# Node stages of a four-layer graph network, reworked to run on tiles two at a time

**Trace summary.** The page is one execution under the profiler, slowest core; times in us unless marked ns, Lnnn a source line. Parts: engine busy times, 40 slices in busy tenths (PEclk is TensorE's granted clock), DMA queues, the critical chain, the costliest instruction groups (busy, mean ns, idle before and its releaser), DMA issues. The chain is left out here.

```text
span 9318.5 us, 112711 instructions
## 1 busy us (share of the span) xinstructions
PE 5342.7 (57%) x17403; PEld 3566.6 (38%) x17404; DVE 5992.1 (64%) x11869; ACT 3369.0 (36%) x10505; POOL 5971.7 (64%) x5944
## 2 busy tenths in 40 slices
PE   0023155555576766577756655565757775577772
PEld 0011044444333332344435434444644443444441
DVE  9989344444699999666667744444356665655556
ACT  0001033332344444688852200000168886133331
POOL 4787777775688887677751157775067775177772
PEclk9999977776677777777768777777877776677775
DMA  1011133334100000445550023333045554244544
GB/s 30 1 15 33 51 104 105 105 105 87 37 11 12 11 11 7 123 133 132 132 100 20 28 83 105 104 105 81 24 113 132 132 132 101 79 131 130 130 130 93
DMA packets 396569, 744.27 MB, mean 80 GB/s; under 512 B 136784, under 2 KB 217696, under 8 KB 395808
## 3 DMA queue, kind: packets, MB, share of 16 engines
q0 software_dynamic: 254432, 564.71, 24.3%
q1 hardware_dynamic: 142016, 178.33, 6.8%
HBM read 685.83 MB, written 56.81 MB: 80 GB/s over the span
## 5 line engine op out<-in xcount | busy, mean ns | idle before, releaser
L689 POOL DMA_INDIRECT pass_g<-tab,pass_stage x3328 | 3166.6, 952 | 1187.0 <-issue 1011.6
L710 PE MATMUL pass_agg<-pass_msg,pass_oh 128*128 128x260 f32 (+2 forms) x6656 | 2525.7, 546 | 796.9 <-ACT pass_msg L659 429.1
L760 DVE TENSOR_TENSOR acc<-acc,pass_agg 128x260 f32 (+2 forms) x4160 | 1762.5, 424 | 1561.2 <-PE pass_agg L710 1138.1
L710 PEld LDWEIGHTS pass_agg<-pass_msg,pass_oh 128*128 128x128 f32 x6656 | 1717.6, 274 | 1481.9 <-ACT pass_msg L659 508.0
L659 ACT ACTIVATE pass_msg<-pass_g,pass_msg 128x64 f32<-128x64 f32 (+1 forms) x7488 | 1954.0, 351 | 10.2
L161 POOL DMA_INDIRECT by_dst<-mamba_spay,mamba_sidx x782 | 1014.8, 1298 | 255.3 <-issue 227.9
L199 POOL DMA_INDIRECT by_src<-place_spay,place_sidx x782 | 829.7, 1061 | 310.7 <-issue 237.6
L689 POOL DMA_INDIRECT pass_g<-table,pass_stage x832 | 788.9, 948 | 269.5 <-issue 253.3
L710 PE MATMUL pass_agg<-pass_g,pass_oh 128*128 128x258 f32 x1664 | 611.0, 545 | 480.6 <-DMA pass_g<-tab,pass_stage 427.0
L698 PE MATMUL pass_ed<-pass_edb,pass_ohT 128*128 x2520 | 340.9, 185 | 776.2 <-issue 677.7
L1157 PE MATMUL mamba_pY<-mamba_hC,ident 128*128 128x448 f32 x896 | 540.9, 740 | 353.7 <-DVE mamba_hC L1447 353.5
(11 more groups left out here) (317 smaller groups left out, 6550.2 us busy)
## 6 DMA issues: line engine op xcount, KB each, us to landing
pass_row<-local_rows SPq DMA_DIRECT2D x318, 256.0 KB
pass_g<-tab,pass_stage POOLq DMA_INDIRECT x3328
pass_g<-table,pass_stage POOLq DMA_INDIRECT x832
tab<-node_row SPq DMA_DIRECT2D x14, 910.0 KB, 4.6
by_src<-place_spay,place_sidx POOLq DMA_INDIRECT x782, 2.1
by_dst<-mamba_spay,mamba_sidx POOLq DMA_INDIRECT x782
node_hin<-tab SPq DMA_DIRECT2D x7, 910.0 KB
tab<-node_row SPq DMA_DIRECT2D x7, 899.5 KB, 5.2
```

Source lines behind the costliest of these rows:

```text
L689: pool.indirect_dma_start(out=g[:, k, j, 0:gw], out_offset=None, in_=table, in_offset=bass.IndirectOffsetOnAxis(ap=stage[:, k, j:j + 1], a ...
L710: pe.matmul(p_agg[j % 4][:, 0:mw], oh[:, k, j, :], msg[:, k % MD, j, 0:mw], start=True, stop=True).then_inc(agg, 1)
L760: dve.tensor_tensor(acc[:, tid, 0:mw], acc[:, tid, 0:mw], p_agg[j % 4][:, 0:mw], ALU.add).then_inc(added, 1)
```

**Timings so far.**

| what | value |
|---|---|
| time, median of 3 | 9315.58 us (9315.19 to 9318.26) |
| the profiled execution | 9320.21 us, span 9318.5 us |
| busy over the span | PE 5342.7, DVE 5992.1, ACT 3369.0, POOL 5971.7 us |
| granted TensorE clock, mean | 0.771 |
| layer 0's node stage: from one group's root on ScalarE to the next | 20.7 us (2293.72 to 2314.46) |
| layer 2's node stage, the same | 41.7 us (6519.17 to 6560.85), up to 43.9 us |
| layer 3's middle, the same | 27.1 us (7928.22 to 7955.31) |
| layer 3's end, the same | 17.4 us (9223.33 to 9240.78) |

**Reference program.**

```python
x = ln(x + gcn(x, W0))                    # layer 0: sum over edges of weight * (x @ W0)[src]
x = ln(x + gps(x))                        # layer 1: 4-head attention, a state-space scan, a feed-forward
# layer 2 (SAGE): mean of the neighbours
h = concatenate((x, segment_sum(x[src], dst) / maximum(counts, 1)), axis=1)
x = ln(x + h @ W_left + b_left + x @ W_right)
# layer 3: two attention layers with a loop edge on the first 2500 nodes
def gat(x, W, a_src, a_dst, b, heads):
    h = x @ W
    w = exp(leaky_relu(es[src] + ed[dst], 0.2) - m[dst])      # es, ed: h dotted with a_src, a_dst by head
    return segment_sum(h[src] * w, dst) / segment_sum(w, dst) + b
x = ln(x + gat(relu(ln(gat(x, W1, ..., 4)) * g + b), W2, ..., 1))
```

**Change tried.**

`Projection` becomes `Product`: two tiles at a time (sub-groups of 2, 2, 2 and 1 tiles), with two output buffers and one or two for the transposes; the attention columns stand in the same weight tile (`wide`, 264 or 258 columns), the result goes to `acc` itself, and the table is stored from there. The node stages of layers 0, 2 and 3 are written on it. In layer 3, the accumulator of a pass starts from the node's own row times its own weight in place of zero, so that `own_edge` and its fetches fall away; in the middle stage gain, shift and relu move into ScalarE's evacuation, and in the last the scaling moves to ScalarE. The SAGE layer's product of x, and its bias, run two tiles at a time during pass 2 (`SageBeside`); its mean is scaled after the product. `b2` is added to `xr` at the start of pass 3.

```diff
+SUBS = [(g, g * G + lo, min(2, G - lo)) for g in range(NG) for lo in range(0, G, 2)]
+NQ = len(SUBS)
+PER = NQ // NG
+AW = D + 2 * HEADS
+class Product:
...
+    def turn(self, pe, q, src):
+        r = len(self.p_turn)
+        if q >= r:
+            pe.wait_ge(self.moved, q - r + 1)
+        _, lo, n = SUBS[q]
+        for i in range(n):
             for k in range(KD):
+                last = pe.transpose(self.p_turn[q % r][:, i, k, :], src[:, lo + i, k * P:(k + 1) * P], self.c.ident[:, :])
+        last.then_inc(self.turned, 1)
+    def move(self, act, q, gain=None, shift=None):
...
+        if gain is None:
+            last = act.activation(self.xT[q % 2][:, :, 0:n, :], p[:, 0:n, :, :].rearrange("p i k n -> p k i n"), ACT.Copy)
+        else:
+            for k in range(KD):
+                last = act.activation(self.xT[q % 2][:, k, 0:n, :], p[:, 0:n, k, :], ACT.Relu, scale=gain[:, k:k + 1], bias=shift[:, k:k + 1])
+        last.then_inc(self.moved, 1)
+    def make(self, pe, q, weight):
+        pe.wait_ge(self.moved, q + 1)
+        if q >= 2:
+            pe.wait_ge(self.taken, q - 1)
+        for i in range(SUBS[q][2]):
+            for k in range(KD):
+                last = pe.matmul(self.out[q % 2][:, i, 0:self.w], self.xT[q % 2][:, k, i, :], weight[:, k, :], start=k == 0, stop=k == KD - 1)
         last.then_inc(self.made, 1)
+    def take(self, act, q, rows):
+        _, lo, n = SUBS[q]
+        act.wait_ge(self.made, q + 1)
+        act.activation(rows[:, lo:lo + n, 0:self.w], self.out[q % 2][:, 0:n, 0:self.w], ACT.Copy).then_inc(self.taken, 1)
...
 # layer0_nodes (the middle stage of layer 3 has the same order)
+                turn(0)
+                for q in range(NQ):
+                    if q % PER != PER - 1:
+                        turn(q + 1)
+                    proj.make(pe, q, wide)
+                    if q % PER == PER - 1 and q + 1 < NQ:
+                        turn(q + 1)
...
 # layer2_nodes
+                for q in range(PER):
+                    sage.turn(pe, q, acc)
+                    sage.make(pe, q, wl)
+                for q in range(NQ):
+                    if q + PER < NQ:
+                        sage.turn(pe, q + PER, acc)
+                    if q % PER == 0:
+                        pe.wait_ge(y_set, q // PER + 1)
+                    proj.turn(pe, q, xr)
+                    if q + PER < NQ:
+                        sage.make(pe, q + PER, wl)
+                    proj.make(pe, q, wide)
...
+                        for i in range(n):
+                            last = dve.scalar_tensor_tensor(xr[:, lo + i, :], sage.out[q % 2][:, i, :], rcnt[:, lo + i, :], xr[:, lo + i, :],
+                                                            ALU.mult, ALU.add)
...
 # layer3_middle, VectorE
+                    link(dve.tensor_tensor(by_head, by_head, bc(rden[:, at, :], 3, HC), ALU.mult))
+                    link(dve.tensor_tensor(s, s, bc(b_sb[:, :], 1, G), ALU.add))
                     grp.stats(link, s, var)
+                    grp.scale(link, g + 1, s, s, var, rooted)
...
 # layer3_end, ScalarE and VectorE
+                    for i in range(G):
+                        x = xr[:, g * G + i, :]
+                        act.activation(x, x, ACT.Identity, scale=rstd[:, g % 2, i:i + 1], bias=bias[:, g % 2, i:i + 1]).then_inc(y_set, 1)
...
+                    for t in range(g * G, (g + 1) * G):
+                        dve.scalar_tensor_tensor(xr[:, t, :], acc[:, t, 0:D], rden[:, t, :], xr[:, t, :], ALU.mult, ALU.add).then_inc(chain, 1)
+                        link.n += 1
+                    dve.wait_ge(chain, link.n)
+                    if g:
+                        center(g - 1)
+                    grp.stats(link, xr[:, at, :], var)
...
 # edge_pass, VectorE's set-up
-                dve.memset(acc[:, :, 0:mw], 0.0).then_inc(zeroed, 1)
+                if own is None:
+                    dve.memset(acc[:, :, 0:mw], 0.0).then_inc(zeroed, 1)
+                else:
+                    dve.memset(acc[:, :, gw:AW], 0.0).then_inc(zeroed, 1)
+                    own_rows = acc[:, :, 0:D].rearrange("p t (h c) -> p t h c", h=heads)
+                    dve.tensor_copy(acc[:, :, D:gw], own[:, :, :]).then_inc(zeroed, 1)
+                    dve.tensor_tensor(own_rows, own_rows, bc(own[:, :, :], 3, hw), ALU.mult).then_inc(zeroed, 1)
+                if bias is not None:
+                    dve.wait_ge(b_got, 16)
+                    dve.tensor_tensor(bias[0][:, :, :], bias[0][:, :, :], bc(b_row[:, :], 1, T), ALU.add).then_inc(zeroed, 1)
...
 # edge_pass, TensorE's loop; one round of the side product to four batches
+                with pe.Fori(1, last_it) as it:
                     for k in range(DEEP):
                         slot(k, it * DEEP + k)
+                        if side is not None and k == 0:
+                            side.turn(pe, it)
+                        if side is not None and k == 2:
+                            side.make(pe, it)
...
+class SageBeside:
...
+    def make(self, pe, it, n=2):
+        wait_alone(pe, self.passed, self.moved, it)
+        wait_alone(pe, self.passed, self.added, it)
+        for i in range(n):
+            for k in range(KD):
+                pe.matmul(self.p_y[:, i, :], self.xT[:, k, i, :], self.wl[:, k, :], start=k == 0, stop=False)
+            last = pe.matmul(self.p_y[:, i, :], self.c.ones[0:1, 0:P], self.b[:, :], start=False, stop=True)
+        last.then_inc(self.made, 1)
+    def add(self, dve, it, n=2):
+        wait_alone(dve, self.passed, self.made, it)
+        x = self.tiles(it, n)
+        dve.tensor_tensor(x, x, self.p_y[:, 0:n, :], ALU.add).then_inc(self.added, 1)
```

More of the change, by code:

```diff
@@ L581, in _, with edge_pass @@
                 link(dve.tensor_copy(e.weight[:, 0:CH], raw[:, 0:CH, 2]))
-def edge_pass(nc, c, name, e, table, acc, heads=0, weighted=False, edtab=None, top=None):
+def edge_pass(nc, c, name, e, table, acc, heads=0, weighted=False, edtab=None, top=None, own=None, bias=None, side=None):
     gw = D + heads
@@ L621, in edge_pass, with _ @@
         with nc.Block() as block:
+            if side is not None:
+                @block.sync
+                def _(sp):
+                    side.sync(sp)
             if heads:
@@ L678, in _ @@
                         slot(k, it * DEEP + k)
+                        if side is not None and k == 0:
+                            side.copy(act, it)
+                        if side is not None and k == 1:
+                            side.move(act, it)
                 for k in range(DEEP):
                     slot(k, NB - DEEP + k, ahead=k == 0)
+                    if side is not None and k == 0:
+                        side.copy(act, last_it, T % 2)
+                    if side is not None and k == 1:
+                        side.move(act, last_it, T % 2)
             @block.gpsimd
@@ L725, in _ @@
                     slot(k, k, first=k == 0)
-                with pe.Fori(1, NB // DEEP) as it:
+                if side is not None:
+                    pe.wait_ge(side.summed, 1)
+                with pe.Fori(1, last_it) as it:
                     for k in range(DEEP):
                         slot(k, it * DEEP + k)
+                        if side is not None and k == 0:
+                            side.turn(pe, it)
+                        if side is not None and k == 2:
+                            side.make(pe, it)
+                for k in range(DEEP):
+                    slot(k, NB - DEEP + k)
+                    if side is not None and k == 0:
+                        side.turn(pe, last_it, T % 2)
+                    if side is not None and k == 2:
+                        side.make(pe, last_it, T % 2)
                 sums(DEEP - 1, NB - 1)
@@ L794, in _ @@
                     dve.tensor_scalar(pad[:, :], e.local[:, :], 0.0, -1.0e30, ALU.is_lt, ALU.mult).then_inc(zeroed, 1)
-                dve.wait_ge(zeroed, 5 if heads else 3)
+                ready = (5 if heads else 3) + (2 if own is not None else 0) + (1 if bias is not None else 0)
+                dve.wait_ge(zeroed, ready)
                 dve.sem_inc(added, 4)
@@ L802, in _ @@
                     slot(k, k, first=k == 0)
-                with dve.Fori(1, NB // DEEP) as it:
+                with dve.Fori(1, last_it) as it:
                     for k in range(DEEP):
                         slot(k, it * DEEP + k)
+                        if side is not None and k == 3:
+                            side.add(dve, it)
+                for k in range(DEEP):
+                    slot(k, NB - DEEP + k)
+                    if side is not None and k == 3:
+                        side.add(dve, last_it, T % 2)
                 add_sums(NB - 1, tiles_of_batch(nc, e, ENG.DVE, NB - 1))
@@ new lines, in projected_rows, with store_rows, split_rows @@
+def projected_rows(c, st, name, turns, heads):
+    return Product(c, st, name, turns, [st.ps(f"{name}_row{i}", [P, 2, 512]) for i in range(2)], D + 2 * heads)
```

(197 more changed lines are left out.)

279 lines of the change are left out of this document (114 added, 165 removed).

**Estimate beforehand.** Node stages stand alone between passes, their engines taking turns, so savings there leave the end: 325 us saved less 25 us given back in the passes is 300 us, so about 9010 us, range 8930 to 9095.

**Outcome.** Run time went down by 3.7%.

The changed kernel took 8970.16 us (median of 4 runs, 8966.97 to 8973.06), the kernel before 9316.92 us (median of 4) in the same comparison: a ratio of 0.9627, 95% interval 0.9612 to 0.9642. The profiled execution has a span of 8965.3 us against 9318.5 us, 353.2 us less.

A forecast was written before the change was run, and what follows sets the result against it.

The forecast's parts named there:

- 325 us from the node stages: Four node stages, alone between passes: savings of 65, 90, 100 and 70 us, which leave the end.
- 25 us given back in the passes: Passes 2 to 4: 20 us for passes 3 and 4 together, 0 to 15 us for pass 2's x products.
- Layer 0: 11.5 us a group, set by TensorE, 65 us saved: Layer 0's node stage: turning, moving and product overlap, so 20.7 us groups become 11.5 us, saving 65 us.
- Layer 2: 29 us a group, 90 us saved: Layer 2's stage: x half leaves, projection overlaps, about 8 us norm wait stays; 42 us groups become some 29, saving 90.
- Layer 3's middle: 12.5 us a group, 100 us saved, by less VectorE work and by overlap: Layer 3's middle: loses five VectorE operations of about 2 us each and overlaps; 27.1 us becomes 12.5, saving 100 us.
- Layer 3's end: 7.5 us a group, 70 us saved: Layer 3's end: seven fused operations and the statistics, scaling on ScalarE; 17.4 us becomes 7.5, saving 70 us.
- part hides behind the gathers: Pass 3 start: own-weight product and bias, about 14 us each, partly hidden by gathers; 20 us given back with pass 4.
- should fit in TensorE's gaps: Pass 2: x products fit beside TensorE's 524 busy of 900 us, giving back 0 to 15 us.
- The way to slower: Pass 2: TensorE at clock 0.75 adds 12 us in 25 rounds, 300 us; node stages bring 200: 9415 us; chance slower 0.03.

**Why the prediction was right in size, and where its sum was off.**

The forecast was 9010 us (8930 to 9095), faster; the measurement was 8970 us. The forecast had 325 us from the node stages less 25 us given back in the passes (from 9315.58 us that gives 9016, put as about 9010); the traces show 397 less 45. These are two errors in opposite directions, one of size and one of mechanism. They cancel in part, 72 against 20 us, and that much of the nearness is luck.

The main cause is the one that was forecast: in the node stages TensorE, ScalarE and VectorE no longer wait for one another over seven tiles at a time, and the work itself got smaller. With the engines made to take turns again in two stages, and the work unchanged, layer 0's stage went from 83.3 to 134.4 us and layer 3's middle from 94.5 to 165.3 us: 122 us, where these two had gained 194. In layer 2's stage and layer 3's end the share of the overlap was not isolated. All these prices are taken from the finished kernel, one edit at a time, and need not add up.

- *Layer 0: 11.5 us a group, set by TensorE, 65 us saved.* The overlap came; measured are 8.28 us and 72.3 us. The mis-sized term is TensorE's time. Before the change it was busy 14.5 us a group in this stage, 11.2 us of it without the narrow products, at a granted clock of 0.68, and the forecast lies close to that; once it waited no more the clock was 0.88 and it was busy 8.2 us a group. Nor does TensorE set the stage alone: VectorE needs the same 8.3 us a group, and the next stage began 14.3 us after TensorE's last product, with GpSimd still scattering rows to `seq` for 7.9 us of them. The narrow products, multiplied by themselves again, cost TensorE 20 us, of which the stage shows 11 (94.7 us).
- *Layer 2: 29 us a group, 90 us saved.* Measured 24.3 to 25.8 us and 124 us. The wait for the group's own norm was forecast at 8 us and is 5.4 us; four rounds of both products take the rest. TensorE sets the stage: with the mean's turning and product done twice, which is the TensorE work of the x half, it took 50 us more, and with the attention columns apart 26 us more. The other 48 us were not isolated: with the two products made to take turns it took only 8.6 us more, but that order put one product into the wait for the norm.
- *Layer 3's middle: 12.5 us a group, 100 us saved, by less VectorE work and by overlap.* Measured about 10.3 us and 121 us. Both halves of the reasoning held: taking turns costs 71 us, gain, shift and relu back on VectorE 46 us.
- *Layer 3's end: 7.5 us a group, 70 us saved.* Measured 6.2 us and 80 us. Scaling back on VectorE costs only 15 us of it. VectorE's busy time in the stage fell from 109.5 to 42.7 us, so most seems to come from the dropped own-edge operations and the bias, which no run put back.
- *New VectorE work at the start of passes 3 and 4, 14 us an operation: "part hides behind the gathers", 20 us in all.* The size of an operation held (13.2 us), but this step failed: the gathers were what stopped. A long VectorE operation with both operands in SBUF held up GpSimd's gather for its whole length, 13.33 us and 12.77 us at the start of pass 3 in place of 0.95, and 13.32 us in pass 4. GpSimd paces the passes (in pass 3 before the change, 832 gathers about 1.25 us apart are 1040 of 1084 us), so they got 23.7 and 12.2 us longer, 36 us in place of 20. With the second operand copied to PSUM first, VectorE's operations took the same 13.2 us, no gather took more than 1.24 us, and the kernel ran in 0.9591 of the time before, in place of 0.9627. The Trainium skill's page "SBUF — State Buffer", section "Who interferes with whom", states that a VectorE instruction with two SBUF inputs contends with a GpSimd instruction that reads SBUF; the trace agrees, with the 13.33 us beside a 13.21 us operation. The same section of the Trainium skill reports a probe in which `tensor_tensor` did not stall a DMA issued by GpSimd; for this indirect gather, which reads its indices from SBUF, the measurement decides: it does.
- *The side products of x in pass 2 "should fit in TensorE's gaps", 0 to 15 us.* The fit held, and the 8.8 us that the stretch with pass 2 lost have another reason: one gather of 9.71 us during the memset of `acc`, with the two-operand sum of the side product's weights queued behind it. With that sum waiting until the memset was done, no such gather was left. From its first gather to its last sums pass 2 took 9.5 us longer than before, and that gather is 8.8 us of them, so the 25 rounds of products cost under 1 us.
- *The way to slower*, TensorE delaying pass 2 by all of its side work, 300 us, did not happen.

**What to carry to other kernels.**

Before an operation is moved into the set-up of a stage that "has slack", look at which engine paces that stage and what it shares with the one that gets the work: here a VectorE operation with two SBUF operands cost the gathers its full length, and a copy of the small operand to PSUM made it free of that. When engines take turns, a forecast for the overlapped version should price TensorE at the pace of its unbroken stretches, not at that of the stage as it stands, and ask which engine will then end the stage: in layer 0 it became GpSimd. Price an undo in the finished kernel by stage, and see that the edit does not move something else into the freed wait.

**What the runs showed of the hardware.**

- A gather was held up by a VectorE operation that had not begun: in pass 2 it stood for 9.71 us while a memset ran, which in the kernel before ran beside gathers of 0.95 us; what differed was the two-operand sum queued behind it. The gather ended 0.8 us after that sum, and a wait in front of the sum removed the stall.
- With TensorE made to wait 0.7 to 0.8 us on either side of each product in layer 0's stage, the same product of two tiles took 2.05 us in 15 rounds and 3.6 to 3.9 us in six, five of them in one stretch of 33 us at a granted clock of 0.50. With waits of 0.7 us in front of each product, but none before most of the turning, 37 of layer 2's 42 two-tile products took 2.0 us.
